# A language-model tower: the last projection, norms, block choice and feed-forward in one block, by chunks of eight token tiles

**Profiler page.** How to read it: one execution, slowest core, us unless ns; L and a number is a source line. 1 busy time by engine, 2 the same in 40 slices (tenths; PEclk the granted TensorE clock), 3 DMA queues, 4 the chain that set the end, 5 groups by cost and what they waited for, 6 DMA issues and landing times. The chain is left out here.

```text
span 3713.6 us, 51398 instructions
## 1 busy us (share of the span) xinstructions
PE 2861.4 (77%) x12967; PEld 1664.4 (45%) x13104; DVE 2430.7 (65%) x8229; ACT 1720.0 (46%) x4285; POOL 471.4 (13%) x630
## 2 busy tenths in 40 slices
PE   4277577777777877777777756889996888597999
PEld 2145233333333333333333335678884666355455
DVE  1244599998998999899999955212246788833211
ACT  1121488788778888878888811112222110001111
POOL 3011000000000000000000000636510334200000
PEclk9777588787878788878888876799996998756999
DMA  5722201101101100110110021256630000000000
GB/s 98 149 98 90 77 17 33 31 18 33 32 17 33 32 26 23 33 30 19 32 32 21 7 83 47 101 167 210 221 129 1 1 1 1 0 0 24 12 11 23
DMA packets 130271, 186.68 MB, mean 50 GB/s; under 512 B 22603, under 2 KB 98587, under 8 KB 124844
## 3 DMA queue, kind: packets, MB, share of 16 engines
q1 hardware_dynamic: 116507, 124.87, 12.3%
q0 software_dynamic: 13456, 58.89, 4.8%
HBM read 126.65 MB, written 68.32 MB: 53 GB/s over the span
## 5 line engine op out<-in xcount | busy, mean ns | idle before, releaser
L687 ACT ACTIVATE sgn<-X,nthr 128x512 bf16<-128x512 f32 x1024 | 722.9, 707 | 113.9 <-DVE nthr L886 112.1
L551 PE MATMUL psS_at<-k_ring,q_ring 128*128 (+1 forms) x959 | 431.7, 502 | 228.8 <-DVE Z L1001 115.9
L551 PEld LDWEIGHTS psS_at<-k_ring,q_ring 128*128 (+1 forms) x1024 | 106.9, 109 | 647.8 <-issue 555.2
L694 ACT ACTIVATE PT<-psT_at 128x512 f32<-128x512 f32 x512 | 291.1, 590 | 216.1 <-PE psT_at L603 209.1
L795 DVE TENSOR_SCALAR_CACHE_REDUCE X<-psS_at 128x512 f32<-128x512 f32 x512 | 336.9, 687 | 50.0 <-PE psS_at L551 36.6
L687 ACT ACTIVATE sgn<-X,thr 128x512 bf16<-128x512 f32 x512 | 363.0, 712 | 13.8 <-DVE X L795 12.3
L788 DVE TENSOR_SCALAR_CACHE_REDUCE M<-X,thr 128x512 bf16<-128x512 f32 x512 | 360.1, 742 | 0.0
L579 PE MATMUL psS_at<-M,push 128*128 128x512 bf16 x512 | 234.2, 457 | 138.0 <-DVE Z L960 137.4
L597 PE MATMUL psT_at<-turn,Z 128*128 128x128 bf16 x2048 | 249.9, 258 | 38.7 <-ACT PT L694 18.3
L597 PEld LDWEIGHTS psT_at<-turn,Z 128*128 128x128 bf16 x2048 | 193.7, 118 | 171.7 <-issue 93.6
L600 PE MATMUL psT_at<-maxT,pick 24*128 24x128 bf16 x2048 | 239.9, 248 | 0.0
(11 more groups left out here) (351 smaller groups left out, 5173.9 us busy)
## 6 DMA issues: line engine op xcount, KB each, us to landing
q_ring<-q_parts SPq DMA_DIRECT2D x256, 64.0 KB, 2.4
k_ring<-k_parts SPq DMA_DIRECT2D x256, 64.0 KB, 2.3
moe_in<-empty_row SPq DMA_DIRECT2D x1, 10062.0 KB
group_rows<-moe_in SPq DMA_DIRECT2D x39, 258.0 KB, 5.2
v_rows<-v_stage SPq DMA_DIRECT2D x8, 1024.0 KB, 4.3
v_now<-v_rows SPq DMA_DIRECT2D x32, 256.0 KB, 3.8
moe_rows<-moe_out SPq DMA_DIRECT2D x8, 1024.0 KB, 8.1
q_parts<-parts SPq DMA_DIRECT2D x16, 384.0 KB, 2.6
```

Source lines behind the costliest of these rows:

```text
L551: return nc.tensor.matmul(psS[:, i, :], flat(ring[0][:, bass.ds(r, 1), i * P:(i + 1) * P]), flat(ring[1][:, bass.ds(r, 1), :]), start=True ...
L687: nc.scalar.activation(sgn[:, 1 if which else 0, ST * u + i, :], X[:, held, ST * u + i, :], ACT.Sign, bias=bias, accum_out=cnt[:, which, S ...
L694: nc.scalar.activation(PT[:, u, j, :], psT[:, j % 2, :], ACT.Exp).then_inc(s["exped"], 1)
```

**Timings so far.**

- median of three runs: 3720.59 us (3716.67 to 3755.13)
- the profiled execution: 3715.57 us, its span 3713.6 us
- TensorE matmuls, share of the span: 2861.4 us, 77%
- VectorE: 2430.7 us, 65%
- ScalarE: 1720.0 us, 46%
- mean granted TensorE clock: 0.823 of full speed

**Computes.**

```python
    # end of the cosine attention (_ln has gain and shift; _phm is x @ W + b, W 256x256)
    attn = attn + qn
    out = _ln(attn, g2, b2)
    return _phm(out, oA, oS, ob) + out
...
    # x is _layernorm(h): NBLK 16 blocks of 64 hidden columns, TOPK 4
    prob = jax.nn.softmax(xf @ router_w.T + router_b, axis=-1)
    _, idx = jax.lax.top_k(prob, TOPK)
    mask = jnp.zeros((n, NBLK), bool).at[jnp.arange(n)[:, None], idx].set(True)
    w1b = w1.reshape(NBLK, BLOCK, IN_F)
    b1b = b1.reshape(NBLK, BLOCK)
    h = jnp.einsum('nd,ibd->nib', xf, w1b) + b1b
    h = jnp.where(mask[:, :, None], h, jnp.zeros((), h.dtype))
    h = jax.nn.relu(h)
    w2b = w2.reshape(IN_F, NBLK, BLOCK)
    y = jnp.einsum('nib,dib->nd', jnp.where(mask[:, :, None], h, 0.0), w2b) + b2
...
    h = h + _L1_attn_ref(_layernorm(h, axis=-1), ...)
    h = h + _L1_ffn_ref(_layernorm(h, axis=-1), ...)
```

**Patch.** The stages after the cosine sums become one block, `tail`, over four chunks of eight tiles (1024 tokens). Per chunk there are the norm with gain and shift (`normalise`), the turning, the projection, the second norm (`centre`), the turning, the logits, the block choice and the mask turning. From the second chunk on, TensorE, ScalarE and VectorE each run the parts of chunk k + 1 between the feed-forward parts of chunk k. The turned rows, projections, logits and masks share two PSUM banks, handed on in the order of the list `order`; the outputs have two banks instead of four. The bias matmuls of the projection and of the outputs are gone: both biases are added on VectorE, to eight tiles at once. In the feed-forward TensorE waits for the ReLU of two steps ago before a hidden part, and for the masked product of two steps ago before a mask spread only. The weights of the feed-forward are loaded as the block begins. `tail` is unrolled where the units were a loop before. Of the new functions that are not shown, `normalise`, `choose_blocks`, `mask_hidden` and `add_output` do for a chunk or a unit what the code before did for its part.

```diff
--- before.py
+++ after.py
@@ cos_attention @@
-        norm_turn(nc, m, sems, "_out", rows, rows, qnT, gains[:, 2, :], gains[:, 3, :])
-
-        with ExitStack() as c2:
...
-            @block.tensor
-            def _(pe):
-                for i in range(TILES):
-                    if i >= 4:
-                        pe.wait_ge(s["oadded"], START + i - 3)
-                    for ch in range(DC):
-                        nc.tensor.matmul(psO[:, i % 4, 0:D], qnT[:, ch, i * P:(i + 1) * P], W[:, 3, ch, :], start=(ch == 0), stop=False)
-                    nc.tensor.matmul(psO[:, i % 4, 0:D], m.ones[0:1, :], bias[:, 3, :], start=False, stop=True).then_inc(s["omade"], 1)
-
-            @block.vector
-            def _(v):
-                for i in range(TILES):
-                    nc.vector.tensor_tensor(m.resid[:, i, :], m.resid[:, i, :], rows[:, i, :], ALU.add).then_inc(s["rows_added"], 1)
-                    v.wait_ge(s["rows_added"], START + i + 1)
-                    v.wait_ge(s["omade"], START + i + 1)
-                    nc.vector.tensor_tensor(m.resid[:, i, :], psO[:, i % 4, 0:D], m.resid[:, i, :], ALU.add).then_inc(s["oadded"], 1)
-                    if i:
-                        v.wait_ge(s["oadded"], START + i)
-                        moments(nc, m, i - 1, m.resid)
-                v.wait_ge(s["oadded"], START + TILES)
-                moments(nc, m, TILES - 1, m.resid)
-
-
...
+        tail(nc, t, m, rows, out)
+
+
+def tail(nc, t, m, rows, out):
+
+
+    s = m.sem["tail"]
     MC = OUTF // P
+    CHUNK = 8
+    CHUNKS = TILES // CHUNK
+    WIDTH = CHUNK * P
+    PAIRS_OF = CHUNK // 2
+    UNIT = SEQ // P
+    UNITS = CHUNK // UNIT
+    order = [("out", 0), ("out", 1), ("sum", 0), ("sum", 1), ("xT", 0), ("logits", 0), ("xT", 1), ("maskT", 0), ("logits", 1), ("maskT", 1)]
+    for k in range(2, CHUNKS):
+        order += [("out", k), ("sum", k), ("xT", k), ("logits", k), ("maskT", k)]
+    sizes = {"out": PAIRS_OF, "sum": PAIRS_OF, "xT": PAIRS_OF, "logits": 1, "maskT": UNITS}
+    pieces = [(kind, k, j) for kind, k in order for j in range(sizes[kind])]
+    signals = {"out": "moved", "xT": "moved", "maskT": "moved", "sum": "added_out", "logits": "read"}
+    bank, used, counted = {}, {}, {"moved": 0, "added_out": 0, "read": 0}
+    for number, piece in enumerate(pieces):
+        signal = signals[piece[0]]
+        counted[signal] += 1
+        bank[piece] = number % 2
+        used[piece] = (signal, START + counted[signal])
+    before = {piece: pieces[number - 2] for number, piece in enumerate(pieces) if number >= 2}
+
...
+        psC = c.enter_context(nc.psum_tensor("psC_tail", [P, 2, 512], F32))
+        psY = c.enter_context(nc.psum_tensor("psY_ffn", [P, 2, 2, D], F32))
...
+        outT = lambda k: m.xT[:, :, k % 2 * WIDTH:(k % 2 + 1) * WIDTH]
+        xT = lambda k: m.xT[:, :, (2 + k % 2) * WIDTH:(3 + k % 2) * WIDTH]
+        tiles = lambda k: slice(k * CHUNK, (k + 1) * CHUNK)
+        wide = lambda ap, n=CHUNK: ap.rearrange("p (o d) -> p o d", o=1).to_broadcast((P, n, D))
+        block = c.enter_context(nc.Block())
...
+            def free(piece):
+                if piece in before:
+                    signal, value = used[before[piece]]
+                    pe.wait_ge(s[signal], value)
+                return bank[piece]
+
+            def moved(piece):
+                pe.wait_ge(s["moved"], used[piece][1])
+
+            def turn_rows(kind, k):
+                ready = {"out": "normed", "xT": "centred"}[kind]
+                pe.wait_ge(s[ready], START + k + 1)
+                for j in range(PAIRS_OF):
+                    at = free((kind, k, j))
                     for ch in range(DC):
+                        for i in range(2):
+                            tr = nc.tensor.transpose(psC[:, at, (ch * 2 + i) * P:(ch * 2 + i + 1) * P],
+                                                     rows[:, k * CHUNK + 2 * j + i, ch * P:(ch + 1) * P], m.ident[:])
+                    tr.then_inc(s["turned"], 1)
+
+            def project_out(k):
+                for j in range(PAIRS_OF):
+                    moved(("out", k, j))
+                    at = free(("sum", k, j))
+                    for i in range(2):
+                        cols = slice((2 * j + i) * P, (2 * j + i + 1) * P)
+                        for ch in range(DC):
+                            mm = nc.tensor.matmul(psC[:, at, i * D:(i + 1) * D], outT(k)[:, ch, cols], m.W_phm[:, 3, ch, :],
+                                                  start=(ch == 0), stop=(ch == DC - 1), skip_group_check=True)
+                    mm.then_inc(s["projected"], 1)
+
+            def logits(k):
+                if k == 0:
+                    pe.wait_ge(s["small"], START + 16 * 6)
+                moved(("xT", k, PAIRS_OF - 1))
+                at = free(("logits", k, 0))
+                for i in range(CHUNK):
+                    for ch in range(DC):
+                        mm = nc.tensor.matmul(psC[:, at, i * BLOCKS:(i + 1) * BLOCKS], xT(k)[:, ch, i * P:(i + 1) * P], rw[:, ch, :],
                                               start=(ch == 0), stop=(ch == DC - 1), skip_group_check=True)
                 mm.then_inc(s["logits"], 1)
+
+            def turn_mask(k):
+                pe.wait_ge(s["mask"], START + k + 1)
+                for u in range(UNITS):
+                    at = free(("maskT", k, u))
+                    for j in range(UNIT):
+                        tr = nc.tensor.transpose(psC[0:BLOCKS, at, j * P:(j + 1) * P], chosen[:, k % 2, u * UNIT + j, :], m.ident[:])
+                    tr.then_inc(s["turned"], 1)
+
+            def spread_mask(k, u, mc):
+                step = (k * UNITS + u) * MC + mc
+                if mc == 0:
+                    moved(("maskT", k, u))
+                if step >= 2:
+                    pe.wait_ge(s["masked"], START + step - 1)
+                nc.tensor.matmul(psM[:, mc % 2, :], spread[:, mc, :], maskT[:, k % 2, u * SEQ:(u + 1) * SEQ],
+                                 start=True, stop=True).then_inc(s["spread"], 1)
+
+            def hidden(k, u, masks=True):
+                moved(("xT", k, 2 * u + 1))
+                for mc in range(MC):
+                    step = (k * UNITS + u) * MC + mc
+                    if step >= 2:
+                        pe.wait_ge(s["relu"], START + step - 1)
+                    for ch in range(DC):
+                        mm = nc.tensor.matmul(psH[:, mc % 2, :], w1[:, ch, mc * P:(mc + 1) * P], xT(k)[:, ch, u * SEQ:(u + 1) * SEQ],
+                                              start=(ch == 0), stop=(ch == DC - 1))
+                    mm.then_inc(s["hidden"], 1)
+                    if masks:
+                        spread_mask(k, u, mc)
+
+            def output(k, u):
+                unit = k * UNITS + u
+                pe.wait_ge(s["masked"], START + (unit + 1) * MC)
+                for j in range(2):
+                    if unit:
+                        pe.wait_ge(s["added"], START + 2 * unit + j - 1)
+                    for i in range(2):
+                        cols = slice((2 * j + i) * P, (2 * j + i + 1) * P)
+                        for mc in range(MC):
+                            mm = nc.tensor.matmul(psY[:, j, i, :], H[:, unit % 2, mc, cols], w2[:, mc, :],
+                                                  start=(mc == 0), stop=(mc == MC - 1), skip_group_check=True)
+                    mm.then_inc(s["made"], 1)
+
+            turn_rows("out", 0)
+            turn_rows("out", 1)
+            project_out(0)
+            project_out(1)
+            turn_rows("xT", 0)
+            logits(0)
+            pe.wait_ge(s["w_loaded"], START + 32)
+            hidden(0, 0, masks=False)
+            turn_rows("xT", 1)
+            turn_mask(0)
+            for mc in range(MC):
+                spread_mask(0, 0, mc)
+            logits(1)
+            output(0, 0)
+            hidden(0, 1)
+            turn_mask(1)
+            output(0, 1)
+            for k in range(1, CHUNKS):
+                more = k + 1 < CHUNKS
+                hidden(k, 0)
+                if more:
+                    turn_rows("out", k + 1)
+                output(k, 0)
+                if more:
+                    project_out(k + 1)
+                hidden(k, 1)
+                if more:
+                    turn_rows("xT", k + 1)
+                    logits(k + 1)
+                output(k, 1)
+                if more:
+                    turn_mask(k + 1)
+
+        @block.scalar
...
+            root(None)
+            keep_turned("out", 0)
+            keep_turned("out", 1)
+            root(0)
+            root(1)
+            keep_turned("xT", 0)
+            act.wait_ge(s["small"], START + 16 * 6)
+            relu(0, 0, range(4))
+            exponentials(0)
+            relu(0, 0, range(4, MC))
+            keep_turned("xT", 1)
+            keep_mask(0)
+            exponentials(1)
+            relu(0, 1)
+            keep_mask(1)
+            for k in range(1, CHUNKS):
```

(206 more changed lines are left out.)

121 lines of the change are left out of this document (8 added, 113 removed).

**Outcome.** Run time went down by 2.7%.

The changed kernel takes 3627.18 us (median of four runs, 3610.61 to 3654.50), against 3721.03 us before (also four runs); the ratio is 0.9727, 95% interval 0.9668 to 0.9785, so it is faster. The span, from the first to the last instruction of the profiled execution, is 3608.8 us against 3713.6.

The account below looks back on a forecast made before the run. TensorE's order of work was taken to bound the part after the cosine sums, 494 us. First chunk 145 us plus later chunks 250 made 395, so 99 us go: 3621 us, range 3590 to 3665.

Parts of the forecast that it names:

- That nothing of TensorE's work can be hidden: After the cosine sums: TensorE's order of work sets the time, so its work can't be hidden, only run at the upper clock.
- That VectorE's norms and the choice hide: In the merged chunks: VectorE's norms and block choice go beneath TensorE's matmuls; no separate size given.
- The first chunk: Opening of the merged block, with little to hide behind: first hidden part at 64 us, end of the chunk at 145.
- The later chunks: Last three chunks: 85, 85 and 65 us of TensorE's work plus 5 us each, 250 us together.
- the turns: Turns of 128 rows on TensorE: half a projection matmul each, 128 x 0.23 = 29 us in all.
- mask turns: Turning of the masks on TensorE: 7 us in all.
- The outputs: Feed-forward outputs on TensorE: eight 256-column matmuls take 3.65 us, 32 x 3.65 = 117 us in all.
- The 5 us for waits and low clock: Added to each later chunk for waits on banks, norms and masks and for half-clock spells after the logits.
- The total: Part after the cosine sums: 395 us, so 99 us go and the kernel takes 3621 us.
- The way to the other side: Small logits matmuls and short waits hold the low clock in half of 340 us: 170 us more, 3790; slower by over 1% 0.04.

**Why the prediction was right, and where it was off.**

**The main cause.** The one-row bias matmuls and the low clock that they kept in the projection make most of the gain. In the kernel before, the projection took 103 us at a granted clock of 0.50 of full speed (1.2 GHz), with TensorE busy for 101 of them. With nothing but its bias matmuls left out, the kernel went from 3713.40 to 3647.02 us. With those of the feed-forward's outputs left out too it took 3623.35 us, about what the whole change takes (3627.18), with each stage still a block of its own. By the traces, from the first norm to the end, the change takes away 109.7 us. Of those, 62.6 go with the projection's bias matmuls, 26.2 more with the outputs', and 20.9 are left for the merging, which also adds both biases on VectorE. In this split the bias-free kernels do less than the changed one, since nothing adds their biases, so 20.9 us is what the merging brings net of that.

The split depends on what is taken away first. With the projection's bias matmuls put back into the merged kernel, the part took 24.5 us more, not 62.6. There the projections of the later chunks begin at full clock, behind outputs, and the one-row matmuls don't lower it. The difference, 62.6 - 24.5 = 38 us, is an estimate of what the low clock cost in the projection, and it goes by either way: by leaving out the one-row matmuls, or by merging the stages. No run merges the stages with both biases left as one-row matmuls.

**That nothing of TensorE's work can be hidden, and that the gain comes from the clock, the bias matmuls and VectorE's work beneath matmuls: right.** In the part concerned TensorE's busy time fell by 101.5 us and its idle time by 8.3. The forecast gave no share to each of the three; the order above was found by the runs.

**That VectorE's norms and the choice hide: right, and the smallest part.** With the next chunk's work put behind the feed-forward instead of inside it, the part took 417.5 us in place of 379.9, so hiding is worth 37.6 us at two chunks. That form, unhidden, is 16.7 us longer than the stages in blocks of their own without biases (400.8). So chunking gives back almost half of what hiding brings. It has eight wide bias adds of 2.29 us on VectorE, and an opening in which the second projection waits 10.9 us for VectorE; how much each of them costs wasn't tried.

**The first chunk: right.** I had put the first hidden part at 64 us and the end of the chunk at 145; they came at 63.6 and 145.6 us. I had counted on VectorE's wide adds and the two shared banks to hold the second projection back: there TensorE waits 10.9 us until VectorE has read the bank that it needs. The 64 and the 145 were not added up from parts, so that they came out within 1 us is partly luck.

**The later chunks: over-sized by 12 us.** I counted 85, 85 and 65 us of TensorE's work and 5 us more each for waits and low clock. They took 84.1, 84.2 and 69.9 us (the last with the store), 238 in place of 250. So the excess lies in the two chunks that also work for the next one. The largest mis-sized term is the turns. I priced a turn of 128 rows at half a projection matmul, 0.23 us, but it leaves one record where a float32 matmul leaves two, and 32 turns took 4.5 us of each chunk in place of 7.4. Eight mask turns took 0.87 us in place of about 1.8. The outputs come next. I took 3.65 us for eight matmuls, from a row that had a one-row matmul on either side. Without those neighbours eight take 13.81 / 4 = 3.45 us, 1.6 us less a chunk; a one-row matmul, taken out, gives back 0.77 us and not the 0.62 of its row. Turns, mask turns and outputs make 5.4 of the nearly 6 us that each of these two chunks is shorter. The 5 us for waits and low clock were about spent: TensorE was idle for 1.8 us a chunk, and the outputs behind the logits took 15.48 and 16.64 us against 13.81 elsewhere. The low clock behind the logits was there, as forecast.

**The total.** The part concerned fell from 494 to 384 us, by 11 us more than the 99 forecast. The stages ahead of it, whose work is the same, ended 5 us later in the profiled execution (at 3225 us and not 3220), so by the profiled spans the change gave 104.8 us, and by the medians 94. That the predicted 3621 lies between the profiled execution (3610.61) and the median (3627.18) is therefore partly luck.

**The way to the other side didn't come.** It was that small matmuls and short waits would hold the low clock in half of the merged work. The mean granted clock was 0.73 in the first 64 us and 0.90 in the rest of the first chunk, but 0.96 and more in the last three, and in the two of them that hold a projection it begins behind outputs at full clock. What I had not seen is why the clock stayed low before. I named the low clock and the one-row matmuls as two things, and the second kept up the first. With each one-row matmul of the kernel before made a matmul over 128 rows, same columns and same number, the kernel went from 3716.75 to 3663.61 us, and the projection from 103 to 44 us. The Trainium skill, "TensorE: Matmul & The Clock Gate", Part 1, says that a monitor sets the clock by how busy TensorE has been. The trace of the kernel before doesn't agree if busy is taken as the profile has it: in the projection TensorE was busy for 20.00 of 20 us at a granted clock of 0.50. The measurement decides.

**Open.** The changed kernel's runs lie between 3610.61 and 3654.50 us, and with the projection's bias put back it had one of 3666.62 beside 3621.32. Only one execution of each kernel is profiled, so where the difference lies isn't shown. Nor is it shown why a matmul over one row keeps the clock low, or from how many rows on it doesn't.

**What to carry to other kernels.**

When TensorE is full and its granted clock is 0.50, look at what its matmuls are before merging stages: here a bias as a one-row matmul behind every two others cost 63 us over 32 tiles, and leaving it out alone brought more than half of what a rewrite of all the stages did. In the merged kernel, where the projections mostly begin at full clock, the same matmuls cost 24.5 us. If a bias must be on TensorE, it can be spread over all 128 rows (bias / 128 in each, against ones), which gives the same sum; in the kernel before it let the clock rise, for 53 us by the medians. Price a merged schedule by taking single parts out of the old kernel and of the new one: hiding was worth 38 us here, and chunking took 17 of them back.

**What the runs showed of the hardware that I had not expected.**

The granted clock depends here on what came before as well as on the instructions. In the projection of the kernel before, the same sequence of two full matmuls and a one-row matmul took 3.15 us a tile, 103 us in all, when it began at 1.2 GHz, and 1.68 us a tile for 39 us when the clock had risen in eight tiles without the one-row matmul first (3667.11 against 3716.75 us for the kernel). In the merged kernel with the projection's bias put back, the bursts that began at 2.4 GHz stayed there (0.99, 1.00 and 1.00) and the half burst that began at 1.2 GHz, behind a wait of 5.2 us, stayed at 0.50 for its 12 us. The clock also falls within the logits, whose matmuls have 16 columns: it was 0.50 in the last 3.4 of their 5.48 us, although TensorE was busy from their start. A wait of 0.67 us stands just ahead of them, and no run takes it away, so the matmuls alone are not shown to be the cause. In the kernel before, 27.6 us of them without a gap stayed at 0.50.
